# Four units of the shared expert among the last steps of attention, and a later tie of the last dispatches

**Profile.** How to read it: one execution, slowest core, us unless ns; L and a number is a source line. 1 busy time by engine, 2 the same in 40 slices (tenths; PEclk the granted TensorE clock), 3 DMA queues, 4 the chain that set the end, 5 groups by cost and what they waited for, 6 DMA issues and landing times.

```text
span 424.6 us, 9907 instructions
## 1 busy us (share of the span) xinstructions
PE 326.5 (77%) x2379; PEld 228.4 (54%) x2380; DVE 276.6 (65%) x976; ACT 209.3 (49%) x553; POOL 235.3 (55%) x284
## 2 busy tenths in 40 slices
PE   0697898986788874168897988898898889888720
PEld 0475665664466653035564666676676667665410
DVE  4668878886797689447554555565565556553696
ACT  1456667555555442344554555555565555554410
POOL 2556765468888888874552245554555455552000
PEclk9998958556555555569999999999999999999975
DMA  8812221223333333423722787776566475414994
GB/s 285 294 35 86 75 104 59 61 89 114 114 114 114 114 116 119 153 97 125 253 83 76 112 140 154 148 143 127 147 130 135 113 162 131 114 18 140 349 352 148
DMA packets 82055, 57.79 MB, mean 136 GB/s; under 512 B 58858, under 2 KB 75501, under 8 KB 82032
## 3 DMA queue, kind: packets, MB, share of 16 engines
q1 hardware_dynamic: 63600, 39.60, 34.2%
q0 software_dynamic: 6912, 17.84, 12.6%
q10 hardware_dynamic: 11520, 0.09, 2.1%
HBM read 24.58 MB, written 24.53 MB: 116 GB/s over the span
## 4 chain that ended last, share of the span: by engine, by line
PE 43%; POOL 22%; DVE 12%; issue 11%; DMA 7%; SPq 2%; ACT 2%; DVEq 0%; ACTq 0%; POOLq 0%
PE bank L716 20%; PE bank L731 12%; POOL slot_rows L1355 8%; DVE x_all L1279 4%; POOL v L1332 3%; POOL r L1334 3%; DMA x_all<-x_dram 3%; PE bank L722 2%; DMA w<-ranked 2%; POOL x_all L1314 2%; POOL rows_all L1342 2%; PE bank L643 2%; POOL trs L1326 2%; PE bank L598 1%; PE bank L624 1%
## 5 line engine op out<-in xcount | busy, mean ns | idle before, releaser
L1382 POOL DMA_INDIRECT ranked<-ctx_all x80 | 78.7, 984 | 78.6 <-ACT ctx_all L577 44.6
L716 PE MATMUL bank<-w,ctx_all 128*128 x480 | 84.7, 313 | 2.0 <-DMA ctx_all<-slot_rows 1.3
L731 PE MATMUL bank<-w,hT 128*128 (+3 forms) x560 | 80.1, 275 | 1.2 <-DVE hT L1264 1.2
L1355 POOL DMA_INDIRECT slot_rows<-rows_all,slot_k x64 | 64.5, 1008 | 28.3 <-PE bank L716 15.6
L1146 DVE SCALAR_TENSOR_TENSOR hid<-bank,silu 128x176 f32<-128x176 f32 x112 | 38.2, 341 | 52.6 <-ACT silu L529 51.1
L529 ACT ACTIVATE silu<-bank 128x176 f32<-128x176 f32 x112 | 35.4, 316 | 52.9 <-PE bank L716 50.8
L731 PEld LDWEIGHTS bank<-w,hT 128*128 128x128 f16 (+1 forms) x560 | 52.3, 98 | 16.3 <-issue 2.9
L534 ACT ACTIVATE hh<-hid 128x176 f16<-128x176 f32 x112 | 39.0, 348 | 38.3 <-DVE hid L1146 35.7
L716 PEld LDWEIGHTS bank<-w,ctx_all 128*128 128x128 f16 x480 | 42.5, 97 | 21.3 <-issue 4.4
L1264 DVE COPY hT<-bank 128x384 f16<-128x384 f16 x80 | 28.6, 358 | 24.1 <-PE bank L724 19.1
L722 PE MATMUL bank<-hal,hh 128*128 128x128 f16 x112 | 25.0, 223 | 23.8 <-DVE hh L1151 11.7
(11 more groups left out here) (139 smaller groups left out, 605.0 us busy)
## 6 DMA issues: line engine op xcount, KB each, us to landing
wst<-w_dram SPq DMA_DIRECT2D x18, 608.0 KB, 3.9
w<-ranked SPq DMA_DIRECT2D x16, 512.0 KB, 8.8
slot_rows<-pad_rows SPq DMA_DIRECT2D x17, 144.0 KB
x_all<-x_dram SPq DMA_DIRECT2D x4, 512.0 KB, 8.0
out_dram<-x_all SPq DMA_DIRECT2D x4, 512.0 KB, 4.5
ctx_all<-ctx_dram SPq DMA_DIRECT2D x1, 1536.0 KB, 10.9
ctx_all<-slot_rows SPq DMA_TRANSPOSE x80
ctx_all<-slot_rows ACTq DMA_DIRECT2D x80, 1.0 KB
```

Of the source, the lines that this page charges most:

```text
L716: i = mm(U[j][:, 0:UP1], xt(2 * part + k), w[:, span(wcol + wpart * WH + k * UP1, UP1)], start=k == 0 and (wpart, part) == (0, 0), stop=k ...
L731: i = mm(y[:, 0:T], hT[0:rows, j, k * P:(k + 1) * P], w[0:rows, span(col, T)], start=start and n == 0, stop=stop and n == len(parts) - 1)
L1355: G.indirect_dma_start(scatter_rows, bass.IndirectOffsetOnAxis(ap=slot_k[:, b * TOPK + k:b * TOPK + k + 1], axis=0), rows32[:, b * ROW32:( ...
L1382: G.indirect_dma_start(ranked, bass.IndirectOffsetOnAxis(ap=pair(m)[1], axis=0), y_sb[:, m % YR, :], None, bounds_check=(TOPK + 1) * TOKEN ...
```

**Old kernel.**

| | before |
|---|---|
| median of 3 runs | 429.07 us |
| profiled execution, its own time | 426.79 us |
| its span | 424.6 us |
| PE, DVE, ACT, POOL busy | 326.5, 276.6, 209.3, 235.3 us |
| 160 to 170 us: PE, DVE, ACT, POOL busy | 3.80, 9.20, 2.71, 8.52 us; granted clock 0.50 |
| 170 to 180 us | 1.81, 4.27, 3.43, 8.57 us; granted clock 0.50 |
| 180 to 190 us | 5.67, 4.79, 4.05, 8.01 us; granted clock 0.67 |
| 190 to 200 us | 8.68, 6.85, 3.87, 5.13 us; granted clock 0.84 |
| 210 to 220 us | 9.85, 5.11, 5.92, 5.33 us; granted clock 1.00 |

**Reference program.**

```python
x = x + xattn(layernorm(x), ctx)        # scores, softmax, layernorm over all latents, relu, projection
xt = layernorm(x)
scores = softmax(xt @ Wg.T)             # 16 experts; 2 of 4 groups, then top 4
h = silu(xt @ W1.T) * (xt @ W3.T)       # for each expert chosen
y = sum(weights * (h @ W2.T))
z = silu(xt @ Ws1.T) * (xt @ Ws3.T) @ Ws2.T   # shared expert
return x + y + z
```

**Change tried.** The first four shared units are issued behind steps 18, 19 (two) and 20 of the attention pipeline, on PE, ACT and DVE. The remaining 18 come after the last step; what is done between units (the routing of the last four tiles on DVE, the counting matmuls on PE) keeps its place counted from the first unit that is left. Seven tiles instead of five are unrolled. On GpSimd the dispatches that wait are those of tiles 12 to 15, for 7 to 22 finished up projections; before, they were those from tile 10 (its last) to 15, for 1 to 21.

```diff
-        S_UNROLL = 5
+        S_UNROLL = 7
+        AMONG = {B + 2: (0,), B + 3: (1, 2), B + 4: (3,)}
+        NA = sum(len(units) for units in AMONG.values())
         POOL_LAG = 11
-        PACED = 10
+        PACED = 12
@@ def pipeline(eng, step, shared_step, between=None)
             for s in range(B, STEPS):
                 step(s, s % 4)
+                for n in AMONG.get(s, ()):
+                    shared_step(n // 2, n % 2, 0, B1)
             between("R", 0)
-            shared_units(eng, shared_step, 0, B1, S_UNROLL, between)
-
-        def shared_units(eng, shared_step, first, last, unroll, between):
-
-            for b in range(first, first + unroll):
-                for u in range(2):
-                    shared_step(b, u, first, last)
-                    between("S", 2 * b + u)
+            shared_units(eng, shared_step, 0, B1, S_UNROLL, between, NA)
+
+        def shared_units(eng, shared_step, first, last, unroll, between, done=0):
+
+            for n in range(2 * first + done, 2 * (first + unroll)):
+                shared_step(n // 2, n % 2, first, last)
+                between("S", n)
@@ PE, between
-                if stage == "S" and n == 4:
+                if stage == "S" and n == NA + 4:
                     count(B - Q)
-                if stage == "S" and n == 7:
+                if stage == "S" and n == NA + 7:
                     transpose_table()
@@ DVE, sstep
                 if isinstance(b, int) and first == 0:
-                    between("S", n)
+                    between("S", n - NA)
@@ GpSimd, scatter_to(k)
-                    n = (b - PACED) * TOPK + k - 2
-                    if n > 0:
+                    n = (b - PACED) * TOPK + k + 7
+                    if b >= PACED:
                         pool.wait_ge(SH["up_mm"], min(n, 2 * B1))
```

**Predicted.** PE wasn't taken as the limit: GpSimd bounds the last attention steps, then routing on DVE, shared units on PE and the last dispatch. Terms: -5.3 + 4.8 + 0.5 - 1 = -1 us, to 428 us, range 423 to 433.

**Effect.** Slower: a run takes 0.71% more time than it did.

The changed kernel takes 430.48 us (median of 19 runs, 426.99 to 432.24) against 427.40 us of the kernel before (19 runs, 423.83 to 432.62). The ratio is 1.0071, 95% interval 1.0047 to 1.0095: slower by 0.7%, some 3 us. The profiled execution took 430.50 us with a span of 428.4 us, against 426.79 and 424.6 us. In the kernel before the first routed expert's matmuls start at 233.50 us; 238.42 us is the start of the fourth expert up projection.

What follows compares the result with a forecast made beforehand.

Steps and rivals of the forecast that it cites:

- Three pitches of 1.75 us saved, the tie counted.: Shared units before the experts: four leave, but the last dispatch now waits for the last unit, so three pitches, 5.3 us, go.
- GpSimd can't undo this.: Dispatches on GpSimd: 16 at the 1.3 us it needs each fit into the time left, so the 5.3 us saved stay.
- The fourth early unit holds routing by 3.5 us.: Between last router and routing's maximum: up projection 2.0 us, silu, product, copy and subtraction about 1.5 us.
- An exp table load of 1.28 us on the path.: Ahead of routing's exp: exp now comes after silu, so it needs a 1.28 us table load of its own.
- The three units before it hold the last router by 0.5 us.: Last attention steps: three units fit PE's idle time, their DVE holds are met by slack, all but roughly 0.5 us.
- PE gets busy earlier and enters the last part with units under way, worth perhaps 1 us.: PE after the last router: an earlier start with units already under way, a gain of perhaps 1 us.
- The start of the experts moves with the last dispatch.: From last router to experts: the chain ends with the last dispatch and its landing; no separate size given.
- The way to slower, 439 us: In-order queues: three 4 us round trips tile 15 waits for, fourth unit and load: 17 us for 5.3 saved; chance 0.07.

**Why the prediction was wrong.**

The forecast was a gain of about 1 us, 428 us in all, within 423 to 433 us. The time, 430.48 us, lies in the range and within 2%, but the sign was wrong: 3 us slower (ratio 1.0071, 1.0047 to 1.0095). That 428 looks only 2.5 us off is luck: the forecast started from 429.07 us, the median of 3 runs, and over 19 runs the kernel before took 427.40 us. From there the forecast change gives 426.4 us, 4 us below what was measured.

The main cause: the four shared units put among the last attention steps saved TensorE 4 x 1.75 = 7.0 us, and the routing of the last four tiles gave 7.0 us back (its slots came at 206.91 instead of 199.87 us), so the shared units before the experts ended when they had before, 230.95 against 230.85 us. (1.75 us is the pitch, the time from one shared unit's up projection to the next.) Routing was late because the fourth early unit and a table load stood ahead of its exp, the three other early units ahead of the last router, and because TensorE then waited and lost its clock. On top of this nil, the change tied the last dispatch of rows to the last up projection instead of the one before it. That moved it from 227.23 to 229.28 us, and the longer wait for the first expert tile (3.04 instead of 1.34 us) left TensorE at half clock for its first 18 matmuls, so that the fourth expert up projection was 3.3 us late. With the tie alone put back by one unit the kernel took 427.11 us, ratio 0.9979 (0.9949 to 1.0009) to the kernel before: no loss.

Point by point:

- *Three pitches of 1.75 us saved, the tie counted.* Right. The tie costs one unit's place: the last dispatch came 2.0 us earlier when the tie was put back alone. With the ties changed alone and no early units the kernel was slower by 0.44% (0.13 to 0.74).
- *GpSimd can't undo this.* Right: the last four dispatches still waited for up projections.
- *The fourth early unit holds routing by 3.5 us.* Measured 3.26 us at routing's maximum, and 0.35 us more between the maximum and the subtraction behind it. With this unit moved back behind attention, routing's maximum followed the last logits by 0.28 instead of 3.54 us, and the kernel was about 2.4 us faster than the changed one (0.5 to 4.3).
- *An exp table load of 1.28 us on the path.* Right, 1.28 us in the trace, and exp came 1.29 us earlier, counted from the router's matmuls, when the early units' silu was replaced by a copy. The page "ScalarE: Activation LUTs" of the Trainium skill, section "Table sets: the hidden batching unit", says that copy and relu are in every set while costly functions anchor sets of their own; the trace agrees, as no load came with ScalarE's copies, and exp between two silus brought two (188.69 and 190.26 us).
- *The three units before it hold the last router by 0.5 us.* It was 1.04 us; mis-sized by half a microsecond. From the first to the last tile's logits it took 138.3 us in the two traces without early units and 139.2 to 139.5 us in the four with early silus, three units or four. In the changed kernel the last row transposes stood behind the matmuls of an early unit: GpSimd's rows were ready at 180.73 us, 0.6 us earlier than before, and the transposes began at 182.43 us, 1.0 us later.
- *"PE gets busy earlier and enters the last part with units under way, worth perhaps 1 us."* This step failed. TensorE did enter with its matmuls done, and then had to wait: the next unit's silu stood in ScalarE's queue behind routing's late exp, exp's new load and the silu load behind exp, which the kernel before has too but runs beside TensorE's matmuls. This left TensorE without a hidden half to transpose for 4.59 us instead of 1.62, its granted clock was 0.50 from 194 to 200 us, and the six up matmuls took 1.97 instead of 1.06 us. Instead of -1 us this stretch added 1.1 us net (7.04 - 5.93) behind exp. Two more executions with the same instructions there, those with the tie put back and with matmuls in the later wait, show 1.0 and 0.3 us. With silu replaced by a copy in the four early units, so that exp needed no load, the stretch from exp to the slots took 15.65 us, against 16.92 in the changed kernel and 15.81 before, and the last dispatch came about 2.5 us earlier: 1.3 the load, 1.3 this stretch.
- *The start of the experts moves with the last dispatch.* The forecast took this for granted and had no term for the clock, which cost 1.3 us more at the fourth expert up projection (3.32 against 2.05 us at the last dispatch). This term was missing. When twelve unused matmuls filled the wait there, the first expert matmuls ran at a granted clock of 1.00 and the kernel was about 2.1 us faster than the changed one (0.22% over the kernel before, -0.03 to 0.47).
- *The way to slower, 439 us: each early unit a round trip of 4 us that tile 15 waits for.* It didn't come: the last router was 1.04 us late. Its sum is off too, as 17 us for 5.3 saved gives 429.07 + 11.7 = 440.8 us.

In one line, for the last dispatch: forecast -5.3 + 4.8 + 0.5 - 1 = -1.0 us; measured -5.3 + 3.3 (unit) + 1.6 (exp and its load) + 1.0 (router) + 1.1 (behind exp) = +1.7 us, against +2.05 in the trace, and 1.3 us more from the clock make the 3.3 us at the fourth expert up projection. With the fourth unit moved back, silu left out of the other three and the tie put back, three early units did pay: ratio 0.9920 (0.9900 to 0.9939), and the last dispatch came 39.35 us behind the router's matmuls where the three single undoings, added, gave 39.7. That leaves no further cost of that size unnamed.

What stays open: a microsecond in one trace is near the 0.8 us by which two executions of the same instructions differed, so the 1.1 us behind exp are rough. How much of them is the half clock and how much the waiting itself was not separated. Nor was it tried to start exp's table load in the 1.68 us in which ScalarE waited for exp's input.

**What to carry to other kernels.**

Idle time on one engine is free only for work whose partners in other queues are off the path: here TensorE had 7 us to spare, but the unit's silu, product and copy stood ahead of routing on ScalarE and DVE, and pulled a table load into the path. Look for the last function of the other table before moving an activation ahead of it. When a producer is tied to the last instead of the last but one of a series, the consumer's start moves by a whole pitch, and the wait that this opens can cost TensorE's clock too.

**What the runs showed of the hardware.**

The clock at the first experts followed the wait ahead of them. In the three kernels where it was 1.34 to 1.38 us the first up projections ran at a granted clock of 1.00 (2.02 to 2.20 us for twelve matmuls). In the four where it was 2.92 to 3.04 us the clock fell to 0.50 and they took 3.54 to 3.70 us, and with the wait filled by other matmuls they were at full clock again. That is 1.2 against 2.4 GHz, and 1.3 to 1.8 us in the traces. The page "TensorE: Matmul & The Clock Gate" of the Trainium skill, section "HAM oscillation — how this bites in real kernels", describes a kernel that waits for a DMA between bursts of matmuls and starts each burst at half rate; the trace agrees with the mechanism, at 3.04 us of wait. The length of a single wait is not all of it: in the kernel before, the clock also fell to 0.50 at 190 to 192 us, after idle times of only 1.62 and 0.76 us (TensorE was busy for 0.54 us from 186 to 188 us and for 1.24 from 188 to 190).

The table load took 1.28 us each time. In the kernel after, the load behind exp began 0.01 us after exp's end (190.25 and 190.26 us), and the silu behind it 0.02 us after the load's (191.54 and 191.56 us).
